# The cosine product of the rotary embedding moved from GpSimd to VectorE in a fused attention and FFN layer

## What was changed

GpSimd no longer multiplies a unit with the cosines. VectorE does it, at the end of its step -4 of the unit, before the sums of squares of that step, with the same operands and result; the wait for a free `rot` buffer moves with it. GpSimd multiplies with the sines, waits for VectorE's product, and adds.

```diff
+        turned_part = sem("turned_part")
...
             def rotate(n):
...
                 pool.wait_ge(biased, n + 1)
-                if n >= RB:
-
-                    pool.wait_ge(proj_done, PLACE[TURN, n - RB] + 1)
                 of, to = y[:, n % YB, :, :], rot[:, n % RB, :, :]
                 if n:
                     pool.wait_ge(rotated, n)
-                pool.tensor_tensor(to, of, over_heads(tabc[:, tab, :]), ALU.mult).then_inc(rot_parts, 1)
                 halves = of[:, :, 0:ROT].rearrange("p h (a d) -> p h a d", a=2)
                 turned_tab = tabs[:, tab:tab + 1, :].rearrange("p o (a d) -> p o a d", a=2)
                 pool.tensor_tensor(rot2[:, :, :, :], halves[:, :, ::-1, :], turned_tab.broadcast_to([P, HG, 2, HALF]),
                                    ALU.mult).then_inc(rot_parts, 1)
-                pool.wait_ge(rot_parts, 2 * n + 2)
+                pool.wait_ge(rot_parts, n + 1)
+                pool.wait_ge(turned_part, n + 1)
                 pool.tensor_tensor(to[:, :, 0:ROT], to[:, :, 0:ROT], rot2[:, :, :, :].rearrange("p h a d -> p h (a d)"),
                                    ALU.add).then_inc(rotated, 1)
...
+            def times_cosines(n):
+                kind, _, j, _ = CHAIN[n]
+                if n < len(UNIT):
+                    dve.wait_ge(tabq_ready if kind == QRY else tabk_ready, 3)
+                dve.wait_ge(biased, n + 1)
+                if n >= RB:
+
+                    dve.wait_ge(proj_done, PLACE[TURN, n - RB] + 1)
+                dve.tensor_tensor(rot[:, n % RB, :, :], y[:, n % YB, :, :],
+                                  over_heads(tabc[:, (TAB_Q if kind == QRY else TAB_K) + j, :]),
+                                  ALU.mult).then_inc(turned_part, 1)
...
                 if m == -4:
                     compressed_low()
+                for n in units_at("rotate", m):
+                    times_cosines(n)
                 for n in units_at("sum", m):
                     sum_squares(n)
```

## The computation

```python
x = hidden_states                       # (4, 1024, 256)
xn = layernorm(x)
q  = rope(rmsnorm(xn @ Wq + bq, qn_w))  # 16 heads of 128, the first 64 of them rotated
ck, cv = keys and values of 256 compressed entries (softmax-weighted blocks of 4 rows)
sparse = softmax(top8(q @ ck.T * scale)) @ cv
lk = rope(rmsnorm(xn @ Wlk + blk, kn_w)); lv = xn @ Wlv + blv
local = softmax(window of 128 rows back (q @ lk.T * scale)) @ lv
s = (0.5 * (sparse + local)) @ Wo + bo
g = silu(W2 @ fwht(silu(xn @ W1.T) * (xn @ W3.T)))
out = x + s * g

def rope(x):      # x1, x2: the first and second 32 columns
    return concat([x1 * cos - x2 * sin, x1 * sin + x2 * cos, rest])
```

## Baseline

| what | value |
|---|---|
| median of 3 runs | 370.51 us (369.74 to 370.93) |
| profiled execution: time, span of its slowest core | 370.46 us, 368.7 us |
| busy: PE, DVE, ACT, POOL | 324.6, 258.6, 237.4, 214.7 us |
| chain that ended last, by engine | PE 62%, DVE 19%, ACT 9%, issue 5%, DMA 3%, POOL 1% |
| POOL rot<-y,tabc (cosines) | x36, 46.2 us |
| POOL rot<-y,tabs (sines) | x36, 29.0 us |
| longest idle of POOL before a group | prob L459, 99.9 us, 92.4 of it until DVE rden |

### Profiler output for the unedited kernel

One profiled execution on the slowest core, in us unless ns is written; L12 is line 12 of the kernel. 1 busy time (PEld: TensorE's weight loads), 2 busy tenths in 40 slices (PEclk: granted clock), 3 DMA queues, 4 the chain that ended last, 5 costly groups with the idle time before them and its releaser, 6 DMA issues.

```text
span 368.7 us, 7021 instructions; the slowest of 8 cores (363.3 to 368.7 us)
## 1 busy us (share of the span) xinstructions
PE 324.6 (88%) x2206; PEld 259.5 (70%) x2206; DVE 258.6 (70%) x879; ACT 237.4 (64%) x616; POOL 214.7 (58%) x263
## 2 busy tenths in 40 slices
PE   8419937886999998989999999989999999999975
PEld 8307723554889786857788877868877887888863
DVE  3583166589698979896787765878697779765341
ACT  1413136396697778776977667948785868856450
POOL 2475469789788778885365634874764645423030
PEclk9765586699899999999999999999999999999999
DMA  6993008203200200041003000000000000000000
GB/s 188 322 317 115 0 0 292 110 0 108 66 0 2 60 0 2 1 130 44 2 0 116 0 3 0 3 0 3 2 2 0 2 2 2 2 14 3 14 13 17
DMA packets 5716, 18.02 MB, mean 49 GB/s; under 512 B 528, under 2 KB 2704, under 8 KB 5168
## 3 DMA queue, kind: packets, MB, share of 16 engines
q1 hardware_dynamic: 5680, 17.57, 14.6%
HBM read 17.05 MB, written 0.52 MB: 48 GB/s over the span
## 4 chain that ended last, share of the span: by engine, by line
PE 62%; DVE 19%; ACT 9%; issue 5%; DMA 3%; POOL 1%; SPq 0%; DVEq 0%; ACTq 0%; POOLq 0%
PE proj L1043 17%; PE context L1122 12%; PE proj L1221 8%; PE score L1043 6%; PE turn L1107 6%; PE proj L1211 4%; DVE prob L835 3%; DMA wst<-wqkv 3%; PE proj L1077 2%; DVE wof L875 2%; PE turn L1154 2%; DVE ss L780 2%; ACT pt L659 1%; DVE ctx_f L802 1%; DVE st L812 1%
## 5 line engine op out<-in xcount | busy, mean ns | idle before, releaser
L459 POOL TENSOR_SCALAR prob<-prob,rden 128x256 f32<-128x256 f32 x64 | 31.3, 489 | 99.9 <-DVE rden L845 92.4
L659 ACT ACTIVATE pt<-turn 128x512 f32<-128x512 f32 x64 | 38.0, 593 | 49.9 <-PE turn L1107 49.9
L434 POOL TENSOR_TENSOR rot<-y,tabc 128x512 f32<-128x512 f32 x36 | 46.2, 1284 | 17.5 <-DVE y L775 15.4
L835 DVE SCALAR_TENSOR_TENSOR prob<-marked,es 128x160 f32<-128x160 f32 (+3 forms) x64 | 49.3, 770 | 0.0
L1122 PEld LDWEIGHTS context<-pt,cvf 128*128 128x128 f32 x256 | 36.5, 193 | 15.4 <-ACT pt L659 8.3
L1122 PE MATMUL context<-pt,cvf 128*128 128x128 f32 x256 | 40.6, 281 | 7.4 <-ACT pt L659 4.1
L1043 PE MATMUL proj<-wch,xnh 128*128 128x512 f16 x112 | 45.7, 408 | 0.6 <-DVE y L775 0.5
L1043 PE MATMUL proj<-wcl,xnh 128*128 128x512 f16 x112 | 45.5, 406 | 0.0
L1043 PE MATMUL proj<-wch,xnl 128*128 128x512 f16 x112 | 45.3, 404 | 0.0
L1122 PE MATMUL context<-pt,vf 128*128 128x128 f32 x256 | 39.1, 275 | 0.0
L1107 PE MATMUL turn<-cs,prob 128*128 128x128 f32 x256 | 38.4, 273 | 0.0
(11 more groups left out here) (145 smaller groups left out, 835.4 us busy)
## 6 DMA issues: line engine op xcount, KB each, us to landing
wst<-wqkv SPq DMA_DIRECT2D x12, 512.0 KB, 6.9
qkb_in<-qkb SPq DMA_DIRECT2D x4, 512.0 KB, 8.3
wof<-wo SPq DMA_DIRECT2D x1, 2048.0 KB, 12.4
stage<-w1t SPq DMA_DIRECT2D x1, 1024.0 KB, 15.2
stage<-w3t SPq DMA_DIRECT2D x1, 1024.0 KB, 19.7
stage<-w2t SPq DMA_DIRECT2D x1, 1024.0 KB, 6.4
sml<-small SPq DMA_DIRECT2D x1, 840.5 KB, 12.3
wof<-x SPq DMA_DIRECT2D x1, 512.0 KB, 4.3
```

What stands on the lines that cost most here:

```text
L434: pool.tensor_tensor(to, of, over_heads(tabc[:, tab, :]), ALU.mult).then_inc(rot_parts, 1)
L459: pool.tensor_scalar(prob[:, h, C:W], prob[:, h, C:W], rden[:, h, 1:2], 1.0, ALU.mult, ALU.mult).then_inc(p_ready, 1)
L659: act.activation(pt[:, i, :], T[i][:, :], ACT.Copy).then_inc(pt_ready, 1)
L835: dve.scalar_tensor_tensor(prob[:, h, 0:ns], marked[:, i, 0:ns], 0.5 * PICKED, es[:, i, 0:ns], ALU.is_ge, ALU.mult, accum_out=den[:, i, 0: ...
```

## Measured

Slower: a run takes 1.1% more time than it did.

The changed kernel takes 374.36 us (374.29 to 375.34, 4 runs), the one before 370.39 us: ratio 1.011, 95% interval 1.0083 to 1.0138. It is slower by 4.0 us. Some executions of the experiments, and of the kernel before beside them, had one die at a lower granted clock and took longer; the ratios leave them out. The profiled execution took 375.34 us, its slowest core 373.2 us.

A forecast was written before the change was run, and what follows sets the result against it. TensorE and VectorE were taken to bound the kernel from 80 to 160 us, TensorE alone from 200 us; +1.3 us on VectorE's path and +1.2 us for held GpSimd made +2.5 on 370.5: 373.0 us, 8 in 10 between 368.0 and 379.0.

The forecast's parts named there:

- VectorE's price, 684 ns for a product, 24.6 us: On VectorE: 36 cosine products, each priced like the bias addition of the same shape at 684 ns, add 24.6 us of work.
- 16 us come back from the selection: On VectorE: two thirds of the 36 units cost the selection a 0.66 us wait for GpSimd's cosine product; 16 us return.
- the 0.66 us of one wait: At VectorE's selection: 0.42 us with GpSimd quiet, 1.08 us while the cosine product ran, taken as a 0.66 us wait.
- The balance: VectorE's work over the kernel: 24.6 us added, 16 us returned, about +9 us left, roughly 2.5 us between 80 and 160 us.
- +1.3 us of the sum for the path between 80 and 160 us: Between 80 and 160 us: half of VectorE's roughly 2.5 us of extra work lies on the path, +1.3 us.
- half price: Between 80 and 160 us: half of VectorE's net added work was taken to lie on the path.
- GpSimd held at its sum, mostly absorbed, +1.2 us with the start: GpSimd's sum and next scaling come about 2 us later, mostly absorbed; short steps and before 80 us cost +1.2 us.
- Nothing gained on the TensorE-bound stretch: From 200 us on, TensorE is busy 39.45 of 40 us and VectorE has 10 us of slack: no gain.
- The other side, 368.0 us by waits given back: From 80 to 160 us: units give back 0.66 us and more, TensorE idle falls 2.5 of 5.7 us; faster, chance 0.22.

## Afterwards

### Why the prediction was right, and which of its terms were mis-sized

The direction and the size held: 373.0 us was forecast within 368.0 to 379.0, and 374.36 was measured, +4.0 us against a sum of +2.5. The mechanism held in part only. Work added to VectorE and GpSimd held up were forecast as costs, and both can cost that much; that two small VectorE operations would wait longer behind GpSimd stood in no term, so that the sum came this near is partly luck.

**Main cause.** Between the searches of the 8th and the 20th tile (the search for a tile's eight largest scores, one a tile; below, the middle stretch), VectorE took on 4.1 us of products, and its waits behind GpSimd shifted from one place to another. By a wait I mean the time of an operation above that of the shortest one of its form. The waits of the selection, which stands ahead of the search in a tile's new scores, fell from 8.8 to 4.6 us, mostly because GpSimd's cosine product is gone. Those of the two small operations between that search and ScalarE's exponentials, one on the denominators (`den`) and one that shifts the maxima (`nm`), rose from 2.6 to 8.0, as GpSimd's other operations now run under them. The stretch grew by 3.67 us of the 4.0. That the place counts was measured by itself: a reduction of 0.67 us added to VectorE in 36 steps of the kernel before lengthened the stretch by 0.74 us where it stood at the end of the step, and by 4.67 us where it stood between the search and the shift of the maxima, where it also brought 4 us more of waits at the two small operations. The chain of waits from 97 to 157 us points the same way. Before, and then after, shares of these 60 us by line (the lines L841 and L851 are the same operation on the denominators, L835 and L845 the selection):

```profile
by line: PE proj L1043 17.3%; PE context L1122 12.3%; PE proj L1221 9.1%; issue 8.0%; DVE prob L835 7.3%; PE score L1043 7.2%; PE turn L1107 5.8%; DVE ctx_f L802 3.4%; DVE ss L780 3.4%; DVE den L841 3.2%; DVE st L812 2.5%; PE proj L1077 2.2
```

```profile
by line: issue 11.7%; DVE den L851 9.6%; DVE prob L845 9.2%; PE proj L1233 9.1%; PE context L1134 6.3%; PE proj L1055 6.1%; DVE nm L838 5.2%; DVE y L773 4.6%; DVE ss L790 4.4%; DVE st L822 4.4%; PE score L1055 4.2%; DVE rot L784 3.6%; DVE k
```

The operation on the denominators grew from 3.2% (1.9 us) to 9.6% (5.8 us) and is now the largest instruction on the chain; TensorE's projections, first before at 17.3%, fell to 6.1%. The selection is on both chains, at 7.3% and 9.2%, so its waits are not free either. I did not make the changed kernel with the small operations out of GpSimd's way, so that the whole 3.67 us would come back from this alone stays an inference: from that pair, from the chain, and from nine kernels, of which the three short in the stretch (up to 53.8 us) have 2.5 to 2.9 us of these waits and the six long ones (55.5 us and more) 5.5 to 9.2. VectorE's busy time goes with the length about as well; the kernel that speaks against it had part of VectorE's other work taken out, was 49.6 us busy in the stretch (48.5 before, 53.1 after) and still 55.5 us long.

Step by step:

- **VectorE's price, 684 ns for a product, 24.6 us.** It took 730 ns, 26.3 us. Right. Nine of GpSimd's products, not ten, start between 80 and 160 us in the kernel before, which takes 0.1 us from the term.
- **16 us come back from the selection.** It gave back 15.5 us (49.3 to 33.8). Right in size, though the 0.66 us of one wait compared two shapes (128x256 at 0.42 us, 128x160 at 1.08); the 128x160 form takes 0.32 us at its shortest, so that wait was 0.76 us. The balance forgot the other takers: the denominators' operation grew by 8.6 us and the maxima's by 0.9, so VectorE's busy time ended at +14.8 us, not at +9. In the stretch that counts, nothing came back on balance: all its waits behind GpSimd were 11.4 us before and 12.6 after, while the product added 4.1. This term, +1.3 us of the sum for the path between 80 and 160 us, is where the size was missed: the stretch, which lies inside this window, lost 3.67 us. Counting VectorE's busy time at half price was the wrong measure as well: with the sum of squares cut short, VectorE was 3.4 us less busy in the stretch and the stretch 1.2 us shorter. Where in the step the time is spent counts as well.
- **GpSimd held at its sum, mostly absorbed, +1.2 us with the start.** That GpSimd would sit and wait was right (130.6 us in all). Its harm was seen in the late scaling of probabilities; it lay in what GpSimd does next, which collides at a worse place. Making GpSimd's sum wait for a signal from VectorE, with no work moved, cost 3.9 us (374.17 us), and with the sum put two steps later the changed kernel took 370.87 us. But that run won its time in the first 98 us and not in the middle: TensorE waited 2.2 us there for GpSimd's rotated keys instead of 8.1, and the mean granted clock from 60 to 95 us was 0.95 or 1.00 on every core, where the changed kernel had 0.85 or 0.86 on six of the eight; which of the two made the gain is not shown. It kept 3.4 us of loss in the middle stretch, 4.4 us of waits then being at the product. With VectorE's product a step earlier, so that GpSimd finds it done and is not held at its sum, the middle stretch still lost 2.8 us. So the hold is one sufficient way to the bad order and not the necessary one. How much of the 4.0 us the hold carries in the change itself stays open, as the savings of the start and the losses of the stretch cannot be told apart there: the start scatters by 5 us from core to core.
- **Nothing gained on the TensorE-bound stretch.** Right, and nothing lost either: 212.92 us from the 20th tile to the end in both kernels, though VectorE had 7.8 us more to do in it. With the eight units around the middle stretch left on GpSimd and the other 28 moved, the kernel took 369.52 us, no slower than before; its stretch from the 20th tile on was 0.9 us longer and the middle one 0.7 us shorter.
- **The other side, 368.0 us by waits given back.** The selection did give back its waits, as that case had it, but in the middle stretch the 4.2 us given back stood against 4.1 us of products and 5.4 us of new waits at the two small operations, and TensorE lost time there instead of winning it (2.3 us less busy from 80 to 160 us).

The selection, the product and the two small operations wait for the rest of a GpSimd operation: `den`, 0.16 us alone, took 2.19 us when it started 0.19 us behind a butterfly of 2.36 us (one stage of the Hadamard transform), and ended with it. The Trainium skill, page "SBUF — State Buffer", section "Who interferes with whom", says that a VectorE instruction with two SBUF inputs contends with a GpSimd instruction that reads SBUF, that `tensor_scalar` in a two-port mode contends too, over VectorE's second port pair, which is GpSimd's only one, and that the one issued second is blocked fully. The traces agree: the bias addition, with an input in PSUM, took 684 ns before and 679 after, the sums of squares, with one input, 676 and 673. In which mode the two small operations ran no trace here shows; that they were held, the traces do.

### What to carry to other kernels

Moving work between VectorE and GpSimd shifts when GpSimd's other operations run, so list every VectorE instruction that can wait behind GpSimd and ask which of them will meet the longest GpSimd operation after the move. The same added time can cost little at one place of a step and most of itself at another, between new data and the result that the next engine needs (0.74 and 4.67 us of length for 4 us of reductions here); busy time alone does not tell the two apart. And look for the stretch in which the engines are tied: here eight of 36 units carried the whole loss, and with the change on the other 28 alone no loss could be measured.

### What the hardware showed that I had not expected

- An operation on 128x2 elements can be the dearest of a step: the one on the denominators took 0.16 us alone and 2.19 us under a GpSimd operation of 2.36 us.
- The place of one instruction in a step was worth a factor of six: six reductions on VectorE in the stretch from the 8th to the 20th tile (4 us) cost 0.74 us at the end of the step and 4.67 us between the search and the shift of the maxima, waits behind GpSimd that came with them included; over the whole kernel 36 of them (24 us) cost 3.9 and 9.3 us by the medians, a factor of 2.4.
